# One sum per group for the kept softmax scores, and one negated maximum per unit of tiles

### Which function is being tuned?

```python
Q, K, V = heads(x @ Wq.T + bq), heads(x @ Wk.T + bk), heads(x @ Wv.T + bv)    # 8 heads of 16
attn = einsum('bhle,bhse->bhls', Q, K) / 4
k = 26                                     # int(5 * log(198))
topv, top_idx = top_k(attn, k)
sm = softmax(topv, axis=-1)
attn_w = zeros_like(attn).at[..., top_idx].set(sm)
out = einsum('bhls,bhse->bhle', attn_w, V)           # then Wo, residual, layernorm, experts
```

### Which lines change?

The top values of a whole group are kept in one tensor of 25 x 40 values per row of a tile. The last round writes its eight values to columns 30 to 37, so that the first 32 columns hold the 24 values of three rounds, six fillers (whose exponential is zero) and the last two. GpSimd adds the negated maxima to these 25 x 32 values in two pieces (tiles 0 to 12 at t = 15 of the group's own step, tiles 13 to 24 at t = 2 of the next), ACT takes one exponential of all 800 values at t = 2, and GpSimd adds them up in five halving steps at t = 3. The inversion on DVE moves from t = 2 to t = 4 and the spreading of the inverses on GpSimd from t = 3 to t = 7. ACT's two small exponentials of each unit and their sums go away. The negated maxima are made with one ACT instruction for each unit. The attention output is scaled in place, without the tensor `OT`.

```diff
+            def gather(g, lo, hi, part):
+
+                pool.wait_ge(top_found[3], g * T + hi)
+                pool.wait_ge(nmax_made, g * T + hi)
+                pool.wait_ge(sum_step, 5 * g)
+                pool.tensor_tensor(topex[:, lo:hi, :], top[:, lo:hi, 0:32],
+                                   nmax[:, lo:hi].rearrange("p (t a) -> p t a", a=1).broadcast_to([128, hi - lo, 32]),
+                                   ALU.add).then_inc(gathered, 1)
+
+            def sum_tops(g):
+
+                pool.wait_ge(topex_made, g + 1)
+                for n, w in enumerate((16, 8, 4, 2, 1)):
+                    if n:
+                        pool.wait_ge(sum_step, 5 * g + n)
+                    pool.tensor_tensor(topex[:, :, 0:w], topex[:, :, 0:w], topex[:, :, w:2 * w], ALU.add) \
+                        .then_inc(sum_step, 1)
...
+                    if t == 15 and s.runs(1):
+                        gather(s.group(1), 0, FIRST, 0)
+                    if t == 2 and s.runs(2):
+                        gather(s.group(2), FIRST, T, 1)
                     if t == 3 and s.runs(2):
+                        sum_tops(s.group(2))
+                    if t == 7 and s.runs(2):
...
-                dve.max(top[:, q.buf, 8 * r:8 * r + 8], src).then_inc(top_found[r], 1)
+                at = 8 * r if r < 3 else 30
+                dve.max(top[:, q.t, at:at + 8], src).then_inc(top_found[r], 1)
...
-                if t == 2 and s.runs(2):
+                if t == 4 and s.runs(2):
...
-                    dve.wait_ge(sum_made, (g + 1) * T)
-                    dve.wait_ge(ri_done, past(g))
-                    dve.reciprocal(rinv[:, :], rsum[s.parity(2)][:, :]).then_inc(inv_made, 1)
+                    dve.wait_ge(sum_step, 5 * g + 5)
+                    dve.wait_ge(tail_inv_made, g)
+                    dve.wait_ge(rwide_made, g)
+                    dve.reciprocal(rinv[:, :], topex[:, :, 0]).then_inc(inv_made, 1)
...
+                if t == 2 and s.runs(2):
+                    g = s.group(2)
+                    act.wait_ge(gathered, 2 * g + 2)
+                    act.activation(topex[:, :, :], topex[:, :, :], ACT.Exp).then_inc(topex_made, 1)
...
+                    if tiles:
+                        last = tiles[-1]
+
+                        act.wait_ge(top_found[0], last.n + 1)
+                        act.wait_ge(gathered, past(2 * last.group - (last.t < FIRST)))
+                        act.activation(nmax[:, ts[0]:ts[-1] + 1],
+                                       top[:, ts[0]:ts[-1] + 1, 0:1].rearrange("p t a -> p (t a)"),
+                                       ACT.Copy, scale=-1.0).then_inc(nmax_made, len(tiles))
...
-                        act.wait_ge(top_found[0], q.n + 1)
-                        act.wait_ge(sum_made, past(q.n - NB + 1))
-                        act.activation(nmax[:, q.buf:q.buf + 1], top[:, q.buf, 0:1], ACT.Copy, scale=-1.0) \
-                           .then_inc(nmax_made, 1)
...
-                    for o in before:
-
-                        act.wait_ge(top_found[3], o.n + 1)
-                        if o.t == 0:
-                            act.wait_ge(inv_made, past(o.group - 1))
-                        act.wait_ge(sum_made, past(o.n))
-                        act.activation(extop[:, :], top[:, o.buf, 0:KEEP], ACT.Exp, bias=nmax[:, o.buf:o.buf + 1],
-                                       accum_out=rsum[o.gpar][:, o.t:o.t + 1]).then_inc(sum_made, 1)
```

More of the change, by code:

```diff
@@ L63, in vit_block @@
     NB = 5
+    FIRST = 13
+    TOP = 40
     PE_LAG = 4
@@ L67, in vit_block @@
     EV_LAG = 4
+    assert KEEP == 3 * 8 + 2
     assert L == 198 and T == 25 and T % NB == 0 and G * H * TAILR == 128
@@ L119, in vit_block @@
         rstd = sb("rstd", [LC, 5, R])
-        top = sb("top", [128, NB, 7 * 8])
+        top = sb("top", [128, T, TOP])
         left = sb("left", [128, NB, L])
         ex = sb("ex", [128, NB, L])
-        nmax = sb("nmax", [128, NB])
-        extop = sb("extop", [128, KEEP])
-        rsum = sb2("rsum", [128, T])
+        nmax = sb("nmax", [128, T])
+        topex = sb("topex", [128, T, 32])
         rinv = sb("rinv", [128, T])
@@ L150, in vit_block @@
         HR = sb2("HR", [LC, R, D])
-        OT = sb("OT", [D, G, L])
         H1 = sb2("H1", [LC, R, D])
@@ L232, in vit_block @@
         exp_made = sem("exp_made")
-        sum_made = sem("sum_made")
+        gathered = sem("gathered")
+        topex_made = sem("topex_made")
+        sum_step = sem("sum_step")
         inv_made = sem("inv_made")
@@ L538, in body @@
                         pool.wait_ge(proj_done, past(g))
-                        pool.tensor_tensor(OT[:, :, :], OS[:, :, :], RI[:, :, :], ALU.mult).then_inc(o_made, 1)
+                        pool.tensor_tensor(OS[:, :, :], OS[:, :, :], RI[:, :, :], ALU.mult).then_inc(o_made, 1)
                     if t == 19 and s.runs(2):
@@ L634, in found @@
                     dve.wait_ge(scored, q.n + 1 + q.t % 2)
-                    dve.wait_ge(sum_made, past(q.n - NB + 1))
+                    dve.wait_ge(gathered, past(2 * q.group - (q.t < FIRST)))
                 else:
@@ L647, in take @@
                 src = pS[q.bank][:, q.cols] if r == 0 else left[:, q.buf, :]
-                what = top[:, q.buf, 8 * r:8 * r + 8]
-                if r == 3:
-                    what = top[:, q.buf, 24:56].rearrange("p (a b) -> p a b", b=8)[:, :, 0:2]
+                what = top[:, q.t, 8 * r:8 * r + 8]
                 dve.match_replace(left[:, q.buf, :], what, src, TAKEN).then_inc(taken[r], 1)
@@ L900, in others @@
                     act.wait_ge(pv_done, g + 1)
-                    act.wait_ge(o_made, past(g))
+                    act.wait_ge(proj_done, past(g))
                     act.activation(OS[:, :, :], pO[:, 0:G * L].rearrange("p (i l) -> p i l", i=G), ACT.Copy) \
@@ L975, in body @@
                     tiles = [q for q in map(s.tile, ts) if q.valid]
-                    before = [q for q in map(s.tile, UNITS[u - 1] if u else (-2, -1)) if q.valid]
-                    for q in tiles:
-                        act.wait_ge(top_found[0], q.n + 1)
-                        act.wait_ge(sum_made, past(q.n - NB + 1))
-                        act.activation(nmax[:, q.buf:q.buf + 1], top[:, q.buf, 0:1], ACT.Copy, scale=-1.0) \
-                           .then_inc(nmax_made, 1)
-                    for q in tiles:
-                        act.wait_ge(nmax_made, q.n + 1)
-                        act.wait_ge(taken[0], tiles[-1].n + 1)
+                    if tiles:
[5 more added lines that the diff above has]
+                                       ACT.Copy, scale=-1.0).then_inc(nmax_made, len(tiles))
+                    for q in tiles:
+                        act.wait_ge(nmax_made, last.n + 1)
+                        act.wait_ge(taken[0], last.n + 1)
                         act.wait_ge(prob_made, past(q.n - NB + 1))
-                        act.activation(ex[:, q.buf, :], pS[q.bank][:, q.cols], ACT.Exp, bias=nmax[:, q.buf:q.buf + 1]) \
+                        act.activation(ex[:, q.buf, :], pS[q.bank][:, q.cols], ACT.Exp, bias=nmax[:, q.t:q.t + 1]) \
                            .then_inc(exp_made, 1)
-                    for o in before:
-                        act.wait_ge(top_found[3], o.n + 1)
-                        if o.t == 0:
-                            act.wait_ge(inv_made, past(o.group - 1))
-                        act.wait_ge(sum_made, past(o.n))
-                        act.activation(extop[:, :], top[:, o.buf, 0:KEEP], ACT.Exp, bias=nmax[:, o.buf:o.buf + 1],
-                                       accum_out=rsum[o.gpar][:, o.t:o.t + 1]).then_inc(sum_made, 1)
                     for t in ts:
@@ L1184, in body @@
                             dst = pO[0:LC, r * D:r * D + D]
-                            pe.matmul(dst, OT[:, r // 2, LC * (r % 2):LC * (r % 2 + 1)], WT[:, 3, :],
+                            pe.matmul(dst, OS[:, r // 2, LC * (r % 2):LC * (r % 2 + 1)], WT[:, 3, :],
                                       start=False, stop=False)
```

### What did one profiled run look like?

How to read it: one execution, slowest core, us unless ns; L and a number is a source line. 1 busy time by engine, 2 the same in 40 slices (tenths; PEclk the granted TensorE clock), 3 DMA queues, 4 the chain that set the end, 5 groups by cost and what they waited for, 6 DMA issues and landing times. The chain is left out here.

```text
span 2273.5 us, 59764 instructions
## 1 busy us (share of the span) xinstructions
PE 1913.6 (84%) x13675; PEld 1559.9 (69%) x13675; DVE 2109.5 (93%) x10741; ACT 1556.8 (68%) x5484; POOL 958.6 (42%) x1731
## 2 busy tenths in 40 slices
PE   3677988888988898898888899888988898888888
PEld 2455776667776676777776677677766777666677
DVE  2899999999999999999999999999999999999920
ACT  2455777777677777777777777777777777777642
POOL 2233444444444444344444434444443444444331
PEclk8687999999999989999999989999899999999765
DMA  9544224444423344343234434332444433240000
GB/s 137 69 53 57 32 44 55 61 61 50 61 40 44 50 61 61 52 60 46 41 47 61 61 53 58 46 45 44 61 61 55 56 48 46 42 60 13 5 5 8
DMA packets 152748, 114.12 MB, mean 50 GB/s; under 512 B 13562, under 2 KB 148072, under 8 KB 152392
## 3 DMA queue, kind: packets, MB, share of 16 engines
q1 hardware_dynamic: 152392, 110.30, 36.4%
HBM read 90.98 MB, written 6.49 MB: 43 GB/s over the span
## 5 line engine op out<-in xcount | busy, mean ns | idle before, releaser
L652 DVE MATCH_REPLACE8 left<-top,left 128x198 f32<-128x198 f32 x2400 | 816.1, 347 | 4.6 <-issue 4.6
L578 POOL TENSOR_TENSOR prob<-left,ex 128x198 f32<-128x198 f32 x800 | 477.6, 610 | 631.3 <-DVE left L652 477.6
L639 DVE MAX8 top<-left 128x8 f32<-128x198 f32 x2400 | 740.7, 350 | 3.0 <-issue 2.2
L1302 PE MATMUL pT<-ident,prob 128*99 128x128 f32 x1600 | 361.6, 311 | 107.3 <-POOL prob L578 80.8
L988 ACT ACTIVATE ex<-pS,nmax 128x198 f32<-128x198 f32 x800 | 295.5, 422 | 180.7 <-DVE left L652 166.6
L1302 PEld LDWEIGHTS pT<-ident,prob 128*99 128x99 f32 x1600 | 234.9, 180 | 230.7 <-POOL prob L578 138.1
L981 ACT ACTIVATE nmax<-top 128x1 f32<-128x1 f32 x800 | 147.9, 199 | 309.8 <-DVE top L639 289.9
L569 POOL TENSOR_SCALAR hotS<-tok_iota,slotv 96x198 f32<-96x198 f32 x256 | 264.6, 1034 | 118.0 <-issue 96.3
L1015 PE MATMUL pA<-tokWT,X 126*99 126x128 f32 (+1 forms) x1280 | 284.8, 353 | 30.6 <-DMA X<-in_x_dram 30.6
L1015 PEld LDWEIGHTS pA<-tokWT,X 126*99 126x99 f32 (+1 forms) x1280 | 263.5, 280 | 31.5 <-DMA X<-in_x_dram 17.5
L996 ACT ACTIVATE extop<-top,nmax 128x26 f32<-128x26 f32 x800 | 253.1, 316 | 38.6 <-DVE top L639 0.2
(11 more groups left out here) (168 smaller groups left out, 3259.6 us busy)
## 6 DMA issues: line engine op xcount, KB each, us to landing
X<-in_x_dram SPq DMA_DIRECT2D x192, 150.1 KB
X<-in_x_dram SPq DMA_DIRECT2D x192, 149.3 KB
X<-in_x_dram SPq DMA_DIRECT2D x192, 148.5 KB
HR<-Hs SPq DMA_DIRECT2D x32, 198.0 KB
out_dram<-Y SPq DMA_DIRECT2D x32, 198.0 KB
QM<-QT SPq DMA_DIRECT2D x248, 24.8 KB, 1.9
PT<-in_L_tok_W_dram SPq DMA_DIRECT2D x1, 294.0 KB, 3.0
PT<-in_L_ffn_b_dram SPq DMA_DIRECT2D x6, 8.0 KB
```

The source lines that it names most:

```text
L578: pool.tensor_tensor(prob[:, q.buf, :], left[:, q.buf, :], ex[:, q.buf, :], ALU.mult) \
L639: dve.max(top[:, q.buf, 8 * r:8 * r + 8], src).then_inc(top_found[r], 1)
L652: dve.match_replace(left[:, q.buf, :], what, src, TAKEN).then_inc(taken[r], 1)
L1302: ins = pe.transpose(pT[m.bank][0:LC, at:at + 128], prob[:, m.buf, LC * c:LC * c + LC], ident[:, :])
```

### How fast was the old version?

| what | value |
| --- | --- |
| median of 3 runs | 2276.37 us (2273.78 to 2276.7) |
| profiled execution | 2275.48 us |
| its span in the profile | 2273.5 us |
| DVE busy | 2109.5 us, 93% of the span |
| PE busy | 1913.6 us, 84% |
| ACT busy | 1556.8 us, 68%, 5484 instructions |
| POOL busy | 958.6 us, 42%, 1731 instructions |

### Faster or slower?

Run time stayed within half a per cent, up by 0.25%.

The kernel after the change takes 2281.60 us (median of 15 runs), against 2276.37 us for the kernel before (15 runs too). The ratio is 1.0025, with a 95% interval of 1.0017 to 1.0034: about 5 us slower. The profiled execution took 2280.19 us.

What follows compares the result with a forecast made beforehand. VectorE was taken to set the time in the steady steps. 3 us more in the drain, less 1 or 2 us from earlier scores, gave 2278 us, with 2270 to 2286 us expected to hold it 8 times in 10.

Steps and rivals of the forecast that it cites:

- a change within 0.2%: Whole kernel: time stays within 0.2% of the kernel before; given a chance of 0.58.
- the class of over 0.2% slower: Whole kernel: slower than the kernel before by over 0.2%; given a chance of 0.22.
- VectorE sets the time and its work stays: Steady steps: VectorE is busy 396.58 of 400 us and keeps its eight selection instructions per tile and its inversions.
- What ACT loses turns into idle time: Steady steps: ACT loses 253.1 us of small exponentials and about half of 147.9 us for maxima, and only idles more.
- In a steady step the halving on GpSimd fits into a slack of 1.6 us ahead of VectorE's inversion, so nothing is added: Steady step: the 3 us halving chain ends near 1055.7, VectorE wants the sums near 1057.3; nothing added.
- In the drain the routing product starts about 3 us later: Drain: halving precedes GpSimd's routing product, the large exponential precedes ACT's router exponential; TensorE waits, 3 us more.
- Scores that come a little earlier may give back 1 or 2 us in the steady steps: Steady steps: of VectorE's standstills, some 18 us over the run, earlier scores win back 1 or 2 us.
- The strongest way to the other side: Steady steps: VectorE's standstills are waits for scores a busy ACT delayed; half of 18 us goes, kernel takes 2268 us.

### Why was the prediction right, and what it missed?

The forecast was 2278 us, with a range of 2270 to 2286 us and a change within 0.2% as the likeliest case. Measured were 2281.60 us: inside the range, but 5.2 us above the kernel before (0.25%) instead of 1.6, in the class of over 0.2% slower, which had been given 0.22. The sum had two terms, 3 us more in the drain and 1 or 2 us less in the steady steps. The first was roughly right (1.8 us measured), the second had the wrong sign (3.8 us more). So the forecast owes its place in the range in part to the range's width.

*VectorE sets the time and its work stays.* Right. It is busy for 2109.5 and 2110.2 us, and MAX8 on scores takes 353 ns in both. GpSimd's 129 us more did not slow it: the mean of the instruction that overwrites the maxima (MATCH_REPLACE8) went from 347 to 346 ns. By the Trainium skill, "SBUF — State Buffer", section "SBUF: two separate sides", GpSimd and VectorE block each other at a shared pair of ports only where VectorE works in a 2-port mode or reads two tensors there. Which of these cases the two instructions are is not shown here; the trace shows no blocking of them.

*What ACT loses turns into idle time.* Right as far as ACT goes: 305 us less work, no time won.

*In a steady step the halving on GpSimd fits into a slack of 1.6 us ahead of VectorE's inversion, so nothing is added.* Right for that wait: it was put at 1052.5 to 1055.7 and ran from 1052.61 to 1055.47, and VectorE inverted the sums without waiting. But GpSimd's product for tile 1 stands behind the halving too, and TensorE waits for it. It began 10.87 us after the first maxima of its group instead of 9.20, TensorE's time at half clock while VectorE had tiles 5 to 8 rose from 6.8 to 28.0 us, and the one gap of 1.14 us at tile 9 came behind such a stretch. It was the smaller effect: moving the halving out of the way in the changed kernel won nothing (2282.67 us). Where ACT had been given useless exponentials it was the larger one: there the same move took the kernel from 2291.19 to 2278.63 us.

*In the drain the routing product starts about 3 us later.* Right in kind, somewhat smaller: from VectorE's first maxima of the last tile it began after 11.75 us instead of 9.48, right behind the halving, and from these maxima to the end it took 113.20 us instead of 111.39. With the product put ahead of the halving that stretch took 108.85 us. How much of the 1.8 us is the halving's stays open, since each is one execution and the state of TensorE's clock may move the product as well: in the kernel before without its small exponentials, which has no halving, TensorE was at half clock when these maxima began, and the product came after 11.33 us.

*Scores that come a little earlier may give back 1 or 2 us in the steady steps.* This step failed, in its sign, and it is the whole of the 3.6 us missed: the steady steps lost 3.8 us (one execution of each kernel). The main cause of the slowdown is the relief of ACT itself. TensorE is no longer held by ACT's copies (24.1 us of waits for them before, none after) and finishes the last work of a step earlier. But the next scores (tiles 1 and 2) wait for the exponential of tile 24, and that waits for VectorE, which has not moved. So TensorE's scattered small waits become one pause between the score of tile 0 and those of tiles 1 and 2: 1.28 us on average, 0.40 us before. In or right after the longest of these pauses its granted clock falls to 0.50, that is 1.2 instead of 2.4 GHz. While VectorE had tiles 0 to 2 it stood there for 79.1 us in all, instead of 11.3. The start of a step is where TensorE is full (embedding, experts, scores), and at half clock the scores of tile 3, otherwise ready up to 3.6 us early, come up to 0.83 us late, nine times in the trace.

Three runs show that this is the cause. Taking the small exponentials out of the kernel before, with the denominators set to 1 and no new work for GpSimd, made it slower by 4 us (2280.15 us, ratio 1.0023, interval 1.0014 to 1.0032), with a pause of 1.23 us and 77.5 us of half clock. Ten unneeded products per step on TensorE, in the time of the pause, brought the changed kernel to 2275.04 us (ratio to before 0.9988, interval 0.9979 to 0.9997), with no gap of VectorE at tile 3. And with the halving out of the way, 800 useless exponentials on ACT took the changed kernel from 2282.67 to 2278.63 us; the waits for ACT's copies came back (11.8 us) and the pause fell to 0.30 us.

*The strongest way to the other side*, that a relieved ACT sends the scores earlier and halves VectorE's standstills, rested on the same error. The scores of tiles 1 and 2 do not wait for ACT's load but for VectorE, through ACT. And from group 1 to group 31 of the kernel before VectorE stood only 2.5 us ahead of scores; the other 10.0 us of its standstills are gaps of at most 0.24 us ahead of its other instructions. So there was little for earlier scores to win.

### What carries over to other kernels?

Before work is taken off an engine that is not the bottleneck, ask which engine it was holding back, and where that one will stand next. If that is TensorE, and the wait at the end of its lead does not move, many small waits become one long one, and its clock may fall just ahead of its fullest stretch. A few products of constants in the pause tell within one run whether the lost clock is the cause, though not which of several pauses lost it, and may be the remedy: here they took the changed kernel from 2281.60 to 2275.04 us.

### What did the runs show of the hardware?

A TensorE that is 85% busy over the whole span still lost its clock around pauses of 1.42 to 2.05 us at the start of nine steps, and was at 1.2 GHz in the full stretch that followed (granted 0.50, 24 products in 5 us where 35 to 40 ran before). The Trainium skill, "TensorE: Matmul & The Clock Gate", section "HAM oscillation — how this bites in real kernels", tells of matrix products that wait for a transfer ahead of every tile and start each one at the low clock. The traces here agree in kind, with a shorter wait, on another engine, in the place of the transfer: half clock while VectorE had tiles 0 to 2 for 79.1 us with the pause, 5.7 us with the pause filled. No rule of length follows from that: in the changed kernel with the useless exponentials on ACT, the clock was also half in three steps without such a pause, behind idle stretches of 2.0 and 0.9 us further ahead.

Where the low clock falls counts, more than how long it lasts. While VectorE had tiles 9 to 24, TensorE was at half clock for 221.0 us in the kernel before and 219.0 us in the kernel after (groups 2 to 30), far longer than at tiles 0 to 2, and the kernel after has no gap of VectorE ahead of tiles 10 to 24 in its steady steps.

Useless work made kernels faster in two cases and slower in one. Ten more products per step on TensorE, and 800 more exponentials with their sums on ACT with the halving moved later, stand in kernels that are 6.6 and 4.0 us faster than the same kernels without them (2281.60 to 2275.04, and 2282.67 to 2278.63). With the halving at its first place the same 800 exponentials made the changed kernel 9.6 us slower (2281.60 to 2291.19).

GpSimd's additions of the negated maxima were cheaper than estimated from its copy: 0.83 us for 384 values and 0.89 us for 416, where the copy of 384 values takes 1.18 us. The five halving steps from 400 values down to 25 took 2.85 us.
